# Turning the next turn's rows right behind each chunk's second layer in a mixture-of-experts stage

**Profile.** The page is one execution under the profiler, slowest core; times in us unless marked ns, Lnnn a source line. Parts: engine busy times, 40 slices in busy tenths (PEclk is TensorE's granted clock), DMA queues, the critical chain, the costliest instruction groups (busy, mean ns, idle before and its releaser), DMA issues. The chain is left out here.

```text
span 1788.0 us, 32074 instructions
## 1 busy us (share of the span) xinstructions
PE 1663.1 (93%) x9332; PEld 1369.2 (77%) x9333; DVE 1547.1 (87%) x3584; ACT 1264.4 (71%) x2105; POOL 799.8 (45%) x581
## 2 busy tenths in 40 slices
PE   3899999999999999999999947899999999999994
PEld 3687777877877877877778826788888888888883
DVE  5999989989989889899899786788888888888883
ACT  3458668577776876686686635777887887887883
POOL 1000004413521441342244256777767766676775
PEclk9999999999999999999999977999999999999997
DMA  7743324435244344334233266566665665665654
GB/s 245 248 150 103 118 72 154 134 115 164 87 136 137 100 143 145 102 128 142 95 107 107 86 224 208 113 111 103 125 105 100 124 107 100 124 108 95 127 82 50
DMA packets 149454, 224.63 MB, mean 126 GB/s; under 512 B 14448, under 2 KB 117488, under 8 KB 149104
## 3 DMA queue, kind: packets, MB, share of 16 engines
q1 hardware_dynamic: 96656, 152.64, 26.6%
q0 software_dynamic: 52704, 70.83, 22.6%
HBM read 131.53 MB, written 91.87 MB: 125 GB/s over the span
## 5 line engine op out<-in xcount | busy, mean ns | idle before, releaser
L635 PE MATMUL acc<-arena 128*128 128x512 f32 x3072 | 774.9, 404 | 30.4 <-DVE arena L1036 28.2
L635 PEld LDWEIGHTS acc<-arena 128*128 128x128 f32 x3072 | 571.2, 189 | 173.1 <-DVE arena L1036 28.1
L1743 POOL DMA_INDIRECT out<-bytes,token x280 | 465.3, 1662 | 199.7 <-issue 107.5
L575 POOL DMA_INDIRECT lists<-xrow,pos x224 | 286.3, 1278 | 547.3 <-DVE xrow L1253 483.0
L819 ACT ACTIVATE arena<-q,faint 128x1024 fp32r<-128x1024 f32 x256 | 294.1, 1149 | 125.6 <-DVE q L1029 124.2
L1029 DVE SCALAR_TENSOR_TENSOR q<-r_row,bent,bytes 128x1024 f32<-128x1024 f32 x256 | 326.1, 1274 | 2.5 <-DMA r_row<-row_terms 2.2
L1036 DVE SCALAR_TENSOR_TENSOR arena<-q,faint,arena 128x1024 fp32r<-128x1024 f32 x256 | 326.7, 1276 | 0.0
L1826 ACT ACTIVATE relu<-ps_a,bias 128x512 f32<-128x512 f32 x280 | 193.4, 691 | 71.4 <-DVE bias L1867 39.1
L1900 DVE TENSOR_TENSOR a_lo<-relu,a_hi 128x512 fp32r<-128x512 f32 x280 | 192.5, 688 | 38.0 <-ACT a_hi L1828 29.9
L1828 ACT ACTIVATE a_hi<-ps_a,bias 128x512 fp32r<-128x512 f32 x280 | 191.9, 685 | 0.0
L1791 PE MATMUL ps_y<-arena,a_hi 128*128 x1120 | 182.1, 284 | 0.0
(11 more groups left out here) (243 smaller groups left out, 2473.2 us busy)
## 6 DMA issues: line engine op xcount, KB each, us to landing
bytes<-lists SPq DMA_DIRECT2D x70, 520.0 KB, 4.9
xbuf<-x SPq DMA_DIRECT2D x56, 512.0 KB, 4.1
xres<-x SPq DMA_DIRECT2D x32, 512.0 KB, 5.1
xrow<-adjT SPq DMA_DIRECT2D x32, 512.0 KB, 5.3
out<-xres SPq DMA_DIRECT2D x32, 512.0 KB, 3.1
xT_tok<-xT SPq DMA_DIRECT2D x56, 256.0 KB, 3.6
r_row<-row_terms SPq DMA_DIRECT2D x16, 512.0 KB, 4.4
out<-bytes,token POOLq DMA_INDIRECT x280, 3.9
```

Of the source, the lines that this page charges most:

```text
L575: pool.indirect_dma_start(A["lists"], bass.IndirectOffsetOnAxis(ap=pos_of(g)[:, u, k:k + 1].bitcast(U32), axis=0), rows_of(n)[:, u % QUAD, ...
L635: done = pe.matmul(acc[a][:, :], gs[:, s, cols], ps[:, n % PRING, ins], start=(s == 0 and i == 0), stop=(s == SLOTS - 1 and i == 2), skip_ ...
L1743: pool.indirect_dma_start(A["out"], bass.IndirectOffsetOnAxis(ap=token[:, s, h, u:u + 1].bitcast(U32), axis=0), y[:, s, h, u, :], None, bo ...
```

**Timings so far.**

| | before |
|---|---|
| median of the runs | 1789.89 us |
| the profiled execution | 1789.84 us, span 1788.0 us |
| TensorE busy, whole span | 1663.1 us (93%) |
| from 1690 to 1740 us (50 us): TensorE busy | 49.52 us, granted clock 1.00 |
| the same 50 us: VectorE, ScalarE, GpSimd busy | 43.34, 40.98, 36.59 us |

**Task.**

```python
def _L0_ffn_ref(features, router_w1, router_b1, router_w2, router_b2, expert_w1, ...):
    ...
    rh = jax.nn.relu(features @ router_w1 + router_b1)
    expert_logits = jax.nn.softmax(rh @ router_w2 + router_b2, axis=-1)
    top_w, top_i = jax.lax.top_k(expert_logits, TOP_K)          # TOP_K = 2 of E = 6
    routing_weights = jax.nn.softmax(top_w, axis=-1)
    h1 = jax.nn.relu(jnp.einsum('bsd,edh->bseh', features, expert_w1) + expert_b1)
    h2 = jax.nn.relu(jnp.einsum('bseh,ehf->bsef', h1, expert_w2) + expert_b2)
    expert_out = jnp.einsum('bsef,efo->bseo', h2, expert_w3) + expert_b3
    sel = jnp.take_along_axis(expert_out, top_i[:, :, :, None], axis=2)
    combined = jnp.sum(sel * routing_weights[..., None], axis=2)
    ...
x = x + _L0_gnn_ref(_layernorm(x, axis=-1), adj, L0_gnn_W, L0_gnn_a)
x = x + _L0_ffn_ref(_layernorm(x, axis=-1), ...)
```

**Modification.** On TensorE, ScalarE and VectorE the turning, copying and splitting of the next turn's chunk h moves from just ahead of the last layer of chunk h to just behind the second layer of chunk h. Both last layers then stand together at the turn's end. No instruction is added or left out.

```diff
@@ tensor: turn(c, s)
-                for l in range(2):
-                    for h in range(PAIR):
-                        layer(c, s, l, h)
                 for h in range(PAIR):
+                    layer(c, s, 0, h)
+                for h in range(PAIR):
+                    layer(c, s, 1, h)
                     if follows(c):
                         turn_rows(c + 1, 1 - s, h)
+                for h in range(PAIR):
                     last_layer(c, s, h, experts[h])
@@ scalar: turn(c, s), inside the loops over l and h
+                        if l == 1 and follows(c):
+                            split_rows(c + 1, h)
                 for h in range(PAIR):
-                    if follows(c):
-                        split_rows(c + 1, h)
                     act.wait_ge(weight_ready, c * PAIR + h + 1)
```

**Outcome.** About level: a run takes 0.21% more time than it did.

The change makes the kernel slower by a little: 1793.22 us (median of 22 runs) against 1789.51 us for the kernel before on the same chips (22 runs), a ratio of 1.0021, 95% interval [1.0013, 1.0029], or 3.7 us. The profiled execution took 1795.79 us, 2.6 us above that median, with a span of 1794.1 us. TensorE is busy 49.12 us of the stretch from 1690 to 1740 us, where it was 49.52 us.

What follows compares the result with a forecast made beforehand. The prediction took TensorE to bound the expert stage's turns, about 19.3 us each. Its one term, 0.2 us more wait in each of 34 turns, added 7 us to give 1796 us, range 1783 to 1804.

Steps and rivals of the forecast that it cites:

- a longer wait of the second transposes: TensorE, second block of transposes waiting for VectorE's split of the first: 0.2 us more in each of 34 turns, 7 us.
- the cover is as long as before: TensorE between the two transpose blocks: the second chunk's second layer, 2.7 us, replaces the first last layer, 2.8 us.
- So it would wait about 0.37 us instead of 0.19 us: TensorE in the turn shown: moved transposes push the second layer's end to 1318.44 us, while VectorE's split ends at 1318.81 us.
- the chain of ScalarE's copy, VectorE's matrix part and its split: Behind the first transposes: copy to 1317.27 us, matrix part to 1317.53 us, then the split of 1.28 us to 1318.81 us.
- Nothing else on the path moves: Rest of the turn: ScalarE and VectorE catch up during both last layers, 5.6 us, and the turn's end keeps its order.

**Why the prediction was right, and where its sum was not.**

The forecast of a slightly slower kernel, 1796 us, came out: 1793.22 us, or 3.7 us more where 7 us were forecast. That it came so close is luck. The one term of the sum, a longer wait of the second transposes, gave 1.4 us and not 7 us. Of what the prediction had as unmoved, TensorE lost 4.6 us to the return of its loop and 3.3 us to small stops in the second and last layers, and won 4.5 us ahead of the second layers; these nearly cancel, and the turns of the profiled execution grew by 4.6 us. (All are sums over 28 or 29 turns of the profiled executions.)

**The main cause.** The transposes of the second chunk's rows need the PSUM tiles of the first chunk's, and these come free with VectorE's split. The change brings nothing because it moves both blocks, so that the second is again reached one layer of TensorE's work after the first, 2.7 us where it was 2.8 us, while ScalarE's copy and VectorE's split behind it are as slow as before. So the wait stays: 10.7 us in 29 turns before, 12.1 us after. With only the first chunk's rows moved, and the second's left between the last layers, this wait was 0.1 us and the kernel took 1777.86 us against 1786.95 us for the kernel before, a ratio of 0.9956 [0.9939, 0.9972]. What the first block gives, moving the second takes away: from 0.9956 to 1.0021 it costs 0.65%, about 12 us, the longer turn's end below included. The prediction said that the cover is as long as before, and that was right.

**"So it would wait about 0.37 us instead of 0.19 us" was mis-sized.** This was the chain of ScalarE's copy, VectorE's matrix part and its split, added up against the end of TensorE's second layer. The trace has the wait at 5.6 us over 23 turns, 0.24 us a turn, from 0.20 us: 0.04 us more instead of 0.2 us, or 1.4 us in 34 turns instead of 7 us. The sum laid records end to end. In the trace a record starts up to 0.1 us before the end of the one ahead (VectorE's matrix part runs from 1319.95 for 0.69 us, the split starts at 1320.56), and that made the split 0.1 us earlier; the second layer ended 0.06 us later. That VectorE's matrix part is a term of the chain was right: with the split put ahead of it the wait fell to 0.20 us a turn by starts, from 0.42 us.

**"Nothing else on the path moves" was wrong, twice.** First, the change makes the turn's end dearer. It removes the block of transposes that stood between the last layers. TensorE's last wait of the turn, for rows that ScalarE has scaled, then leaves only some 1.9 us of matmuls behind it (in the turn read ScalarE is done at 1326.70 us and the last layer at 1328.57 us; before it was 3.1 us, 1322.22 to 1325.29 us), and the return of TensorE's loop, in every second turn, comes in sight: 0.4 us each, 5.5 us in 29 turns where it was 0.9 us. Two runs show it. With the loop's body written out to eight turns, the gap was gone at all turns inside a pass, so it is the return and no data (the kernel itself took 1807.94 us, as each return of the long body stopped TensorE for 3.7 to 4.1 us). With the second chunk's last layer in PSUM tiles of its own, so that the last wait comes earlier, the same loop showed 1.7 us, and the kernel took 1785.39 us, a ratio of 0.9981 [0.9969, 0.9993], 7.1 us less than the change. The larger part of this is not the return: some 5.5 us of stops in 28 turns, where the second last layer waits for the PSUM tiles of the first, went with it.

The Trainium skill, in "Runtime: NRT & Kernel Launch", section "Instruction fetch mechanics", says that a taken branch to a page of code that isn't at hand has to fetch it before it goes on. The body of eight turns agrees: its return took 3.4 to 4.1 us, with 84 packets on the instruction queue instead of 48, and the trace has two of them around each pause (they begin at 1286.15 and 1290.14 us around the pause from 1286.94 to 1290.89 us). The body of two turns fetched nothing: the changed kernel's trace has no packet on that queue from 1168.9 to 1769.5 us. What its return of 0.4 us waits for is not shown by any run here.

Second, TensorE's wait ahead of the second layers nearly went, 5.2 us in 29 turns to 0.7 us, and nothing in the prediction has it. The row adds of GpSimd begin when VectorE has finished a row block, and after the change the one that meets the next turn's first splits starts 0.55 us later in the turn: in two turns read, 3.31 us behind the start of the next turn's first layer before the change, 3.86 us after it. Before, VectorE's copy of the next matrix started 1.23 us after such an add and took 0.54 us; after, it comes ahead of that point of the add and takes 0.43 us, and the second split, on which TensorE's second layer waits, is 0.3 us earlier. With the adds held back by one row block in the kernel before, the time didn't change (1787.55 us, ratio 1.0006 [0.9995, 1.0016]), as the adds came to the good place in some turns and to a worse one in others. Turn by turn the dependence is plain: before the change the 23 turns whose add begins ahead of the first split hold 4.75 us of the wait (5.0 us by unrounded starts), and the 6 others 0.22 us; after it only 3 turns have the add ahead, with 0.60 us, and the 26 others have 0.08 us. So the add's place goes with the whole of the 4.5 us, though no run put the add where it was wanted in every turn.

The Trainium skill, in "SBUF — State Buffer", section "SBUF: two separate sides", says that VectorE in a two-port mode and GpSimd lock one pair of ports against each other for a whole instruction. The trace agrees that the two hold each other up: copies come late behind an add, and adds grow to 2.05 us from 1.54 us where the copy starts 0.97 us behind them. It doesn't agree on the whole instruction: the late copies start 1.23 us into an add whose record lasts 1.54 us, and at 1579.37 us in the kernel before a copy of 0.43 us runs 0.20 us behind the start of an add of 1.54 us, neither of them longer than elsewhere.

Left open: with the split put ahead of the matrix part the kernel took 1790.45 us, a ratio of 1.0012 [1.0001, 1.0023] to the kernel before, though 6 us of waiting left the 29 turns against the change. The ratios of the two kernels allow 1.6 us of gain with some 2.5 us to either side, and no run shows where the rest of it went.

**What to carry to other kernels.**

When two blocks of work share a buffer, moving both forward keeps their distance and so their wait; move the one that starts the chain and leave the one that waits. Count for each engine how much work stands behind its last wait of a loop's turn: the loop's return is free only as long as that work covers it, as 3.1 us of matmuls nearly did here and 1.9 us did not. And records laid end to end overstate a chain by their overlaps, which here was about half of the difference that was forecast for one wait.

**What was not expected of the hardware.**

A longer loop body was dearer here, not cheaper. With eight turns in TensorE's loop both kernels lost 16 to 18 us. The page's row of the instruction queue (packets, MB, share of 16 engines) of the changed kernel and of the one with the long body:

```profile
q8 instruction: 48, 0.79, 0.2%
```

```profile
q8 instruction: 84, 1.38, 0.3%
```

The whole program with 16 passes of the short body takes 48 packets, and with 4 passes of the long one 36 more, some of them for the longer code itself. With the short body the queue is silent from 1168.9 to 1769.5 us; with the long one a packet comes about once a turn (some 19 us apart), and two around each return. After a stop of some 4 us the granted clock was 0.50 from 1290 to 1295 us, the 1.2 GHz level, and the first matmuls of the turn came 0.43 us apart instead of 0.23 us; the turns behind such a return took 20.6 to 21.9 us instead of 19.2 us. The windows of that stretch in the changed kernel with the long body (us, busy us and count of each engine, PEclk, DMA share, GB/s):

```profile
1280.00:1290.00 10.00, 6.80 (x56) 6.60 (x56) 8.47 (x24) 5.63 (x12) 5.95 (x4) 0.95 0.46 55
1290.00:1295.00 5.00, 4.11 (x10) 3.24 (x11) 0.00 (x0) 1.06 (x2) 4.09 (x4) 0.50 0.82 221
1295.00:1305.00 10.00, 10.00 (x48) 8.23 (x46) 7.84 (x14) 8.49 (x15) 4.67 (x3) 0.95 0.54 77
```
